# Pooling batches on four 64x64 tiles over two banks, transposes in bank halves, and extra units' rows by way of DRAM

## The diff under test

Ten batches (those at places "P", `PAIR_OF`) are pooled with twice as many matmuls of 64 rows by 52 columns, partitions 0-63 into `g_ps` and 64-127 into `tr_ps[1]`; VectorE multiplies them in two instructions. A transposed unit takes one half of its bank, by the parity of its pair. The columns of the first extra unit are still turned back; the rows of the other five are copied from `emb` to a DRAM tensor and back by the SyncE queue, and those units are transposed as the main ones are. Places of transposes and one exponential are moved, and VectorE's pooling stands later in its order.

```diff
-        TURN_AT = {1: (0, "T"), 2: (0, "U"), 3: (1, "A"), 4: (1, "U"), 5: (1, "C"), 6: (2, "T"), 7: (2, "C"), 9: (3, "C"),
-                   11: (4, "E"), 12: (4, "E"), 13: (5, "P"), 15: (6, "B"), 17: (7, "P"), 21: (9, "P"), 22: (10, "S")}
+        TURN_AT = {1: (0, "A"), 2: (0, "B"), 3: (0, "E"), 4: (1, "U"), 5: (1, "E"), 6: (2, "T"), 7: (2, "E"), 9: (3,
+                   "C"), 10: (4, "U"), 11: (4, "P"), 13: (5, "P"), 15: (6, "C"), 18: (8, "S"), 19: (8, "U"), 21: (9,
+                   "U"), 24: (11, "S"), 25: (11, "U"), 29: (13, "U"), 31: (14, "P")}
...
-        UNTURN_AT = {5: (1, "B"), 11: (4, "P"), 17: (7, "T"), 23: (10, "S"), 29: (13, "T"), 31: (15, "S")}
-        STAGE_AT = {5: (1, "P"), 11: (3, "E"), 17: (6, "U"), 23: (9, "U"), 29: (12, "B"), 31: (14, "P")}
-
-        LATE_EXP = (3, 9, 14)
+        UNTURN_AT, STAGE_AT = (1, 'B'), (1, 'U')
+
+        LATE_EXP = (3, 9, 12, 14)
...
+        PAIR_OF = {q: p for (p, place), qs in POOL_AT.items() if place == "P" for q in qs}
...
+        def turned_cols(v):
+
+            lo = v // 2 % 2 * TURN_COLS
+            return tr_ps[v % 2][:, lo:lo + TURN_COLS]
+
+        def g_halves(q):
+            lo = PAIR_OF[q] % 2 * TURN_COLS
+            return [bank[:, lo:lo + HALF] for bank in (g_ps, tr_ps[1])]
+
+        def turns_late(v):
+
+            return (v // 2 - 1, "P") in POOL_AT and TURN_AT[v][1] in "BCE"
...
+            def bring_rows(n):
+
+                s, x = divmod(n, UE)
+                for group in KEPT[n - 1]:
+                    v0, v1 = group[0], group[-1] + 1
+                    k = 2 * MAIN_AT.index(v0) - s * KM
+                    sp.wait_ge(gathered[MAIN_AT.index(v1 - 1)], 2 * H * 16)
+                    for v in group[:-1]:
+                        sp.wait_ge(gathered[MAIN_AT.index(v)], 2 * H * 16)
+                    for c in range(C):
+                        sp.dma_start(extra_rows[s, c, k * SPARE:(k + 2 * len(group)) * SPARE, :].rearrange(
+                                         "(k q) d -> q k d", q=SPARE),
+                                     emb[Q * c + F:Q * (c + 1), 2 * v0:2 * v1, :, :].rearrange(
+                                         "q k h d -> q k (h d)")).then_inc(extra_kept, 16)
+                sp.wait_ge(pads_made, len(EXTRA_AT) - 1)
+                sp.wait_ge(extra_kept, 16 * C * sum(len(g) for g in KEPT[:n]))
+                v = EXTRA_AT[n]
+                for c in range(C):
+                    sp.dma_start(emb[Q * c:Q * c + F, 2 * v:2 * v + 2, :, :].rearrange("f k h d -> f k (h d)"),
+                                 extra_rows[s, c, 2 * x * F:2 * (x + 1) * F, :].rearrange(
+                                     "(k f) d -> f k d", f=F)).then_inc(extra_loaded[n - 1], 16)
...
+                if q in PAIR_OF:
+                    v = 2 * PAIR_OF[q] + 3
+                    if v < NU and not turns_late(v):
+
+                        pe.wait_ge(emb_t_ready, (v + 1) * 2)
+                    for j in range(4):
+                        n = 4 * q + j
+                        for h in range(H):
+                            m = 4 * (n // 2 - lo) + 2 * h + n % 2
+                            for t, half in enumerate(g_halves(q)):
+                                rows, cs = slice(2 * Q * t, 2 * Q * (t + 1)), slice(2 * t, 2 * t + 2)
+                                mm = nc.tensor.matmul(half[D * h:D * (h + 1), j * 2 * F:(j + 1) * 2 * F], emb[rows, n, h, :],
+                                                      att_diag[rows, b % 2, m, cs, :].rearrange("p c i -> p (c i)"),
+                                                      start=True, stop=True)
+                    mm.then_inc(g_ready, 1)
+                    return
...
             def at_place(p, place):
-                for v in at(UNTURN_AT, p, place):
-                    rows_again(v)
+                if UNTURN_AT == (p, place):
+                    rows_again(EXTRA_AT[0])
                 for v in at(TURN_AT, p, place):
-                    if v in TURNED:
-                        spread(v)
-                    elif v in LEFT:
-                        left_factor(v)
-                    if v in MAIN_AT:
+                    spread(v)
+                    if v in MAIN_AT[:NEEDS[0] + 1]:
                         spread_extra(v)
-                for v in at(STAGE_AT, p, place):
-                    if v in COLUMNS:
-                        spread_columns(v)
-                    stage(v)
+                if STAGE_AT == (p, place):
+                    stage()
...
+            for v in EXTRA_AT[1:]:
+                nc.vector.memset(emb[:, 2 * v:2 * v + 2, :, :], 0.0).then_inc(pads_made, 1)
...
+                if q in PAIR_OF:
+                    for t, g in enumerate(g_halves(q)):
+                        cs = slice(2 * t, 2 * t + 2)
+                        mult = nc.vector.tensor_tensor(half.rearrange("p (n c) i -> p n c i", c=C)[:, :, cs, :],
+                                                       g.rearrange("p (n c i) -> p n c i", c=2, i=F),
+                                                       e.rearrange("p (n c) i -> p n c i", c=C)[:, :, cs, :], ALU.mult)
+                    mult.then_inc(g_used, 1)
+                    return
...
             for p in range(NPOS):
-                for q in POOL_AT.get((p - 1, "P"), ()):
-                    if q != EARLY // 2 - 1:
-                        pooling(q)
...
                 for v in [v for v in range(1, NU) if TURN_AT[v][0] == p]:
+                    if v % 2 == 1:
+
+                        for q in POOL_AT.get((p, "P"), ()):
+                            pooling(q)
                     if v == NU - 1:
-                        pooling(EARLY // 2 - 1)
                         early_features()
                     products(v)
```

More of the change, by code:

```diff
@@ L45 @@
 MAIN_AT = tuple(v for v in range(NU) if v not in EXTRA_AT)
-LEFT, DIRECT = EXTRA_AT[2:4], EXTRA_AT[4:]
-COLUMNS = LEFT + DIRECT
-TURNED = tuple(v for v in range(NU) if v not in COLUMNS)
 NEEDS = tuple(s * UM + ((x + 1) * 2 * F - 1) // (2 * SPARE) for s in range(NS) for x in range(UE))
+KEPT = tuple(tuple(g for g in (tuple(v for v in MAIN_AT[NEEDS[n - 1] + (n > 1):NEEDS[n] + 1] if a < v < b)
+                               for a, b in zip((-1,) + EXTRA_AT, EXTRA_AT)) if g) for n in range(1, len(EXTRA_AT)))
 BLOCKS = ((0, 6), (6, 12), (12, 18), (18, 24), (24, 28), (28, 32))
@@ L58 @@
 BATCH = 2 * X
+TURN_COLS = X * Q
+HALF = BATCH * F // 2
 MAIN_COLS = NS * KM * C
@@ L125, in afm_kernel @@
         emb = sb("emb", [128, 2 * NU, H, D])
-        extra_t = sb("extra_t", [128, NS, C, KM * SPARE])
+        extra_t = sb("extra_t", [128, C, 2 * (NEEDS[0] + 1) * SPARE])
         extra_stage = sb("extra_stage", [128, 2, C, Q])
@@ L139, in afm_kernel @@
         pooled = sb("pooled", [128, BH])
+        extra_rows = nc.dram_tensor("extra_rows", (NS, C, KM * SPARE, H * D), F32, kind="Internal").ap()
         feat = sb("feat", [FEA, B])
@@ L175, in afm_kernel @@
         rows_back = sem("rows_back")
-        columns_ready = sem("columns_ready")
-        left_ready = sem("left_ready")
+        pads_made = sem("pads_made")
+        extra_kept = sem("extra_kept")
+        extra_loaded = [sem(f"extra_loaded{n}") for n in range(1, len(EXTRA_AT))]
         turned = sem("turned")
@@ L290, in _, with diagonal @@
             sp.dma_start(feat[D:FEA, :], dx_t).then_inc(dx_loaded, 16)
-            for b in range(LAST - 1):
+            def diagonal(b):
                 sp.wait_ge(compact_ready, b + 1)
@@ L300, in _ @@
                     diag_piece(sp.dma_start, b, c, diag_ready)
+            def bring_rows(n):
[18 more added lines that the diff above has]
+                                     "(k f) d -> f k d", f=F)).then_inc(extra_loaded[n - 1], 16)
+            diagonal(0)
+            bring_rows(1)
+            bring_rows(2)
+            diagonal(1)
+            bring_rows(3)
+            diagonal(2)
+            bring_rows(4)
+            diagonal(3)
+            bring_rows(5)
             for h in range(H):
@@ L334, in turn @@
             def turn(v):
-                if v in EXTRA_AT:
-                    pe.wait_ge(rows_back, EXTRA_AT.index(v) + 1)
+                if v == EXTRA_AT[0]:
+                    pe.wait_ge(rows_back, 1)
+                elif v in EXTRA_AT:
+                    pe.wait_ge(extra_loaded[EXTRA_AT.index(v) - 1], 16 * C)
                 else:
                     pe.wait_ge(gathered[MAIN_AT.index(v)], 2 * H * 16)
-                if v - 2 in DIRECT:
-                    pe.wait_ge(rows_back, EXTRA_AT.index(v - 2) + 1)
-                elif v >= 2:
+                if v >= 2:
                     pe.wait_ge(prod_ready, (v - 1) * 2)
+                if v % 2 == 1 and turns_late(v):
+                    for q in POOL_AT[v // 2 - 1, "P"]:
+                        pe.wait_ge(g_used, q + 1)
                 for kk in range(2):
-                    last = nc.tensor.transpose(tr_ps[v % 2][:, kk * 128:(kk + 1) * 128],
```

(46 more changed lines are left out.)

## What the kernel has to compute

```python
embeds = emb_table[jnp.arange(F)[None, :], sx]            # B=512, F=26, D=64
i1, i2 = np.triu_indices(F, k=1)                          # 325 pairs
bi = embeds[:, i1, :] * embeds[:, i2, :]
a = relu(einsum('bpd,da->bpa', bi, att_w_W) + att_w_b)    # A=64
w = softmax(einsum('bpa,ao->bpo', a, att_d_W) + att_d_b, axis=1)
att_out = jnp.sum(w * bi, axis=1)
x = concatenate([att_out, dx], axis=-1)                   # 64 + 13
x = (x - mean(x, 0)) * rsqrt(var(x, 0) + EPS) * bn_gamma + bn_beta
x = relu(x @ w1 + b1); x = relu(x @ w2 + b2); x = relu(x @ w3 + b3)
out = sigmoid(x @ wf + bf)
```

## The kernel as it stood

| | before |
|---|---|
| median of 3 runs | 182.09 us |
| profiled execution, its own time | 182.13 us |
| profiled execution, span | 180.3 us |
| TensorE busy | 170.6 us (95%) |
| VectorE busy | 139.2 us (77%) |
| ScalarE busy | 126.6 us (70%) |
| GpSimd busy | 99.2 us (55%) |
| TensorE's share of the chain that ended last | 87% |
| mean granted TensorE clock | 0.991 |

### Profiler output for the unedited kernel

The page is one execution under the profiler, slowest core; times in us unless marked ns, Lnnn a source line. Parts: engine busy times, 40 slices in busy tenths (PEclk is TensorE's granted clock), DMA queues, the critical chain, the costliest instruction groups (busy, mean ns, idle before and its releaser), DMA issues.

```text
span 180.3 us, 4515 instructions
## 1 busy us (share of the span) xinstructions
PE 170.6 (95%) x1868; PEld 78.5 (44%) x1868; DVE 139.2 (77%) x181; ACT 126.6 (70%) x228; POOL 99.2 (55%) x113
## 2 busy tenths in 40 slices
PE   6998399999999999999999999999999999999985
PEld 6993123332333323334343434343435343549961
DVE  6232936767879798789989899978899999959751
ACT  8714366968697877978687888777986688564244
POOL 3777777777777777777777777777740000000000
PEclk9999789999999999999999999999999999999999
DMA  0321110111111421111511111501111300000000
GB/s 19 76 36 25 29 28 23 35 25 26 32 26 32 68 41 33 22 29 31 81 33 22 29 28 32 86 24 28 33 22 22 40 4 2 0 4 0 7 0 0
DMA packets 15612, 5.10 MB, mean 28 GB/s; under 512 B 13580, under 2 KB 13915, under 8 KB 15592
## 3 DMA queue, kind: packets, MB, share of 16 engines
q0 software_dynamic: 3328, 3.41, 9.1%
q1 hardware_dynamic: 12264, 1.40, 5.6%
HBM read 3.77 MB, written 0.00 MB: 21 GB/s over the span
## 4 chain that ended last, share of the span: by engine, by line
PE 87%; DVE 5%; ACT 5%; issue 1%; POOL 0%; DVEq 0%; POOLq 0%; ACTq 0%
PE z_ps L369 42%; PE s_ps L383 22%; PE g_ps L407 6%; PE z_ps L429 5%; PE tr_ps L346 4%; ACT hid L545 3%; DVE prod L711 3%; PE tr_ps L429 2%; PE z_ps L474 1%; PE tr_ps L354 1%; PE tr_ps L407 1%; PE z_ps L423 1%; PE z_ps L488 1%; DVE pooled_i L778 1%; DVE pooled L784 1%
## 5 line engine op out<-in xcount | busy, mean ns | idle before, releaser
L327 POOL DMA_INDIRECT emb<-in_L_rec_emb_table,rows_all x100 | 94.4, 944 | 30.5 <-issue 30.5
L545 ACT ACTIVATE hid<-z_ps,att_bias 128x872 f32<-128x872 f32 (+1 forms) x96 | 90.8, 990 | 29.0 <-PE z_ps L369 28.8
L711 DVE TENSOR_TENSOR prod<-tr_ps,emb_t 128x2496 f32<-128x2496 f32 x30 | 82.7, 2756 | 24.8 <-ACT extra_t L505 12.6
L369 PE MATMUL z_ps<-prod,att_w 64*64 64x436 f32 (+1 forms) x768 | 83.9, 548 | 2.8 <-DVE prod L713 1.9
L383 PE MATMUL s_ps<-hid,att_d_slide 128*32 128x325 f32 x512 | 41.7, 443 | 0.2
L369 PEld LDWEIGHTS z_ps<-prod,att_w 64*64 64x64 f32 x768 | 24.0, 133 | 40.1 <-issue 23.7
L383 PEld LDWEIGHTS s_ps<-hid,att_d_slide 128*32 128x32 f32 x512 | 13.5, 109 | 28.5 <-issue 18.3
L497 ACT COPY emb_t<-tr_ps 128x208 f32<-128x208 f32 x28 | 9.5, 338 | 10.6 <-PE tr_ps L346 10.6
L429 PE MATMUL z_ps<-ident 128*128 128x128 f32 x84 | 12.3, 319 | 1.7 <-POOL ident L315 1.7
L346 PE MATMUL tr_ps<-ident,emb 128*128 128x128 f32 x56 | 11.1, 292 | 2.2 <-DMA emb<-in_L_rec_emb_table,rows_all 2.2
L429 PEld LDWEIGHTS z_ps<-ident 128*128 128x128 f32 x84 | 12.1, 234 | 1.7 <-POOL ident L315 1.7
(11 more groups left out here) (91 smaller groups left out, 87.3 us busy)
## 6 DMA issues: line engine op xcount, KB each, us to landing
emb<-in_L_rec_emb_table,rows_all POOLq DMA_INDIRECT x100, 2.4
att_diag<-att_compact SPq DMA_DIRECT2D x16, 63.4 KB
w_sb<-in_L_rec_w SPq DMA_DIRECT2D x1, 128.0 KB
w_sb<-in_L_rec_w SPq DMA_DIRECT2D x1, 77.0 KB
emb<-in_L_rec_emb_table,rows_first POOLq DMA_INDIRECT x4
sx_in<-in_r_sx SPq DMA_DIRECT2D x1, 52.0 KB, 1.8
b_sb<-in_L_rec_b SPq DMA_DIRECT2D x3, 0.5 KB
att_w<-in_L_rec_att_w_W SPq DMA_DIRECT2D x2, 16.0 KB, 2.2
```

What stands on the lines that cost most here:

```text
L327: nc.gpsimd.indirect_dma_start(emb[:, 2 * v + kk, h, :], None, table.rearrange("f v d -> (f v) d"), bass.IndirectOffsetOnAxis(ap=rows[:, h ...
L369: mm = nc.tensor.matmul(z_ps[kk * A:(kk + 1) * A, 2 * (n % 2) + h, 0:width], att_w2[rows, :], cols[rows, kk, lo:lo + width], start=True, s ...
L545: nc.scalar.activation(hid[:, u % HID_RING, :, lo:lo + width], z_ps[:, 2 * (n % 2):2 * (n % 2) + 2, 0:width], ACT.Relu, bias=att_bias[:, : ...
L711: nc.vector.tensor_tensor(slot[:, :, 0:NFULL].rearrange("p x (s i) -> p x s i", i=F), left, right, ALU.mult).then_inc(prod_ready, 1)
```

## Forecast, written ahead of the run

The prediction took TensorE to bound the kernel, busy almost all the time from 40 to 170 us. 182.1 us before, less 3.4 us saved, plus 1.0 us given back, made about 179.7 us, range 177.7 to 181.7.

## On the chip

Run time went up by 8.5%.

The kernel takes 197.59 us (median of 5 runs, 197.28 to 198.5) where the kernel before takes 182.25 us (181.93 to 183.56) beside it: ratio 1.0846, 95% interval 1.0809 to 1.0883. The profiled execution took 197.47 us, its span is 195.7 us, and the mean granted TensorE clock is 0.956.

A forecast was written before the change was run, and what follows sets the result against it.

The forecast's parts named there:

- the one sentence on those rows: Rows sent through DRAM come in time, each unit being transposed several gathers after the last it needs; no wait charged.
- the sentence on the other side: VectorE falls behind; TensorE waits 0.5 us in each of ten pairs and for late DRAM rows: 183.5 us; slower 0.12.
- the 3.4 us saved already: On TensorE's path: 3 us from ten shorter pooling batches and 0.4 us from two transposes fewer.
- What a batch on 64x64 tiles costs: On TensorE, a pooling batch at a place "P" takes 0.55 us instead of 0.86 us, saving 0.3 us.
- Ten batches times that saving: TensorE, busy almost throughout 40 to 170 us, gains 0.3 us at each of ten batches, 3 us in all.
- Given back, 1 us: VectorE's second multiply per batch (0.1 us each, idle 7 to 8%) and relu stalls behind shorter batches together cost 1 us.
- Transposes and ScalarE: TensorE makes net two transposes fewer, at 0.38 us a pair, saving 0.4 us; ScalarE sheds copies.

## Looking back

### Why the prediction was wrong

**Main cause of the 15.3 us loss: the order of SyncE's list.** SyncE issues DMAs in the order of its program, and a wait stops everything behind it. The change puts the copy of the first rows that go through DRAM (those of unit 11) behind the layout of the first softmax block's weights, which is ready at 57.6 us, while the rows were ready at about 50 us (the last gather issued at 47.71 us, 2.5 us to land). The copies then took from 61.28 to 69.4 us, and TensorE stood idle for 11.91 us ahead of unit 11's transpose. The same happened in small for unit 31 behind the last such layout (1.43 us). With the copy for unit 11 issued ahead of the layout, and nothing else changed, the kernel took 183.72 us instead of 197.59 us; with unit 31's ahead as well, 181.57 us. So 16.0 us hung on the order of two entries, and the rest of the change together was worth nothing clear of noise (ratio to the kernel before 0.9981, interval 0.9953 to 1.0009; runs at full clock 181.50 against 181.23 us). The Trainium skill, page "DMA: Bandwidth & Descriptors", section "Anatomy of one DMA — SWDGE (gpsimd) path", says of DMA engines that they do not wait on semaphores and that any such wait is made by the issuing sequencer before dispatch. What stands behind a waiting DMA in one program then waits with it. This trace, of SyncE's queue, agrees: no row copy was issued before the 57.58 us of the layout.

**The step that failed** was the one sentence on those rows: I took them to come in time, because each unit is transposed several gathers after the last that it needs. That counted the data and not the queue, and put the wait at nothing; it was 11.91 us. The kernel had the order in plain sight (the layout of block 0 ahead of the first copy), and the trace of the kernel before had its time: the first layout was issued at 58.59 us, while TensorE turned unit 11 back (from 58.15 us), which is where the kernel after wants unit 11's rows.

```profile
58.15 0.44 PE L354 MATMUL tr_ps<-ident,extra_stage 128*128 128x128 f32 x2
```

```profile
58.59 82.62 SPq L249 DMA_DIRECT2D att_diag<-att_compact  x16
```

Behind 58.59 us still come the layout's own issue (3.65 us in the kernel after), then the issue of eight copies, their landing, four reads and theirs, 8.1 us in the kernel after (61.28 to about 69.4 us). From 58.15 us that makes a wait of some 12 us (58.59 + 3.65 + 8.1 is 70.3 us). The order and the 58.59 us could be read before the run; the two durations are from the trace behind it. Late rows stood in the sentence on the other side, but without a price of their own: ten pairs at 0.5 us on top of the 3.4 us saved already give 183.7 us, and the sentence ended at 183.5 us.

**Half clock behind the hole.** The mean granted clock was 0.57 from 69 to 74 us, after 11.9 us without work on TensorE, and two hidden rounds there took 3.17 us instead of 1.69 us: 1.5 us, and as much behind the second wait (3.21 us; the clock was 0.60 from 163 to 166 us). The prediction had no term for it. The page "TensorE: Matmul & The Clock Gate" of the Trainium skill (section "What's actually happening") gives 1.2 GHz as the idle level and 2.4 GHz as the busy one; the trace agrees with durations close to double.

**What a batch on 64x64 tiles costs.** I took 0.55 us for it against 0.86 us, a saving of 0.3 us each. From its first matmul to the next round it took 0.55 us in most places (96.67 to 97.22 us), 0.59 us in the first (87.41 to 88.00 us), and 0.48 us right behind a wait of 0.30 us (105.95 to 106.43 us). This size was right. It fits four matmuls abreast with a fixed cost that keeps a batch over half of 0.86 us; that it is a fixed cost was not tried.

**Ten batches times that saving** was wrong. With the queue mended, pooling the old way cost only 0.9 us by the medians (182.46 against 181.57 us) and 0.3 us between runs of like clock (181.79 against 181.50 us), not 3 us. Two things took the rest, and neither was VectorE. First, the second bank is that of the odd transposes, so TensorE waited 2.4 us in five places until ScalarE had emptied it; four of these waits were 0.2 to 0.3 us and one 1.33 us, against a saving of 0.28 us a batch; where such a wait of 0.30 us was left, the batch saved 0.04 us. With five transposes one place earlier this fell to 0.3 us and the kernel took 180.53 us. Second, the gathers: with the earlier places, kernels with and without tiles stand at 100.19 and 100.33 us at the transpose of unit 21, both after a wait for GpSimd's gather (1.32 and 1.04 us), so the three batches ahead of it save nothing. There the tiles were worth 1.86 us (182.39 against 180.53 us), mostly six batches at 0.28 us, and some 0.3 us of it is that the old pooling lost by the earlier places. The page on PSUM ("PSUM — Partial Sum Buffer", section "PSUM bank collisions raise a hardware error") of the Trainium skill says that different row tiles may not access one bank at the same time, and that two engines may not access one bank in the same quadrant of partitions at once; that would be why a second bank and the wait are needed, which no run here tried.

**Given back, 1 us** for VectorE and relu. The two rounds behind a short batch took 1.83 us where they take 1.69 us behind a long one, so 0.14 us a batch is handed back, and the 0.28 us are net of it. I had put such a loss down to relu; no row shows what these 0.14 us wait for. For VectorE I misread its own idle time: 18.39 and 18.09 us busy of 20 leave 8 to 10%, not 7 to 8%. It was not the limit that I feared; in the kernel with both copies ahead TensorE never waited for products after 26 us, and once for 0.3 us until VectorE had read the pooled values.

**Transposes and ScalarE.** I forecast 0.4 us for two transposes fewer and said that ScalarE is relieved. The kernel with mended queue and old pooling, which holds all of this, took 182.46 us against 182.21 us beside it (1.0004, interval 0.9981 to 1.0028). No gain is seen there, and at full clock it is 0.6 us slower (181.79 us in four runs against 181.23 us in three); where the time went was not tried.

### What to carry to other kernels

When a diff puts DMAs on an engine that already issues others, write its list down in order, with the time at which each entry's wait ends in the trace before, and the time at which the consumer wants the data; an entry is as late as the latest wait ahead of it, plus all issues. Here that decides 16 us, while the tiles decide 2 us at most. A shorter instruction group on a saturated engine pays only where nothing else (here the gathers, or the bank that it shares) sets the next step. And before two medians a few tenths apart are compared, the runs are sorted by their granted clock: here 0.6 of a difference of 0.9 us was a different mix of runs.

### What the runs showed of the hardware

- The way through DRAM and back for a unit's rows is short when nothing blocks it: the last write's issue ended at 51.88 us and the first read was issued at 53.92 us, 2.0 us later, in the kernel with unit 11's rows first. For unit 11 in the kernel after, the last write took 2.31 us to land and the last read 1.69 us, of 6 to 26 KB a piece.
- SyncE mostly needs 0.3 to 0.4 us to issue a small copy (medians 305 and 375 ns, the longest 1.6 us) and 0.81 to 0.86 us for one of the weight layouts (median 827 ns, the longest 1.56 us). Eight copies and four layouts were 6.8 us of the queue's time (3.17 and 3.65 us).
- 32 matmul instructions of 64 rows by 52 columns on four tiles took 0.55 us in most places and 0.48 us right behind a wait, 17 and 15 ns each; 16 of 128 rows by 104 columns on two took 0.86 us, 54 ns each.
- One stretch at half clock goes with about 1 us of this kernel's time: the runs of the kernel before at a mean granted clock of 1.00 took 181.23 us by the median (3 of 25), those at 0.99 took 182.20 us (18 of 25). In its profiled execution the clock was 0.66 from 20 to 25 us, after TensorE had waited 2.2 us for a gather and, behind one transpose, 0.8 us for products.
